# Another order of loading, casting and projecting the weights at the head of an attention and FFN kernel

## The edit

The loads, casts and projections of the head take another order. Wk comes first, cast by ScalarE into `wK`; x for chunks 2 and 3 gets buffers of its own. TensorE does the K blocks of the first two pairs before M, the first four of them k-strip by k-strip as the casts come. Wx is then cast by GpSimd, Ww by VectorE in column halves; M is formed in eight banks, all left halves first, each right half in the bank whose left half was evicted. Of the projections only Z0, Z1 and R0 to R3 stay ahead of slot 0; Z2, Z3 and R4 to R7 go into slot 0. GpSimd casts Wr, Wv and two strips of Wo, VectorE the other six strips of Wo inside slot 0. No dequantisation is left in slot 0; slots 12 to 14 have four instead of three. The broadcast loads of the scales go behind the Wo loads.

```diff
-PRE = ([("Z", i) for i in range(2)] + [("K", i) for i in range(4)] + [("Z", i) for i in range(2, 4)]
-       + [("K", i) for i in range(4, 8)] + [("R", i) for i in range(4)])
+PRE = [("K", i) for i in range(8)] + [("Z", i) for i in range(2)] + [("R", i) for i in range(4)]
 def slot_fill(s):
     p = s // 2 + 1
-    blks = [("V", 2 * s), ("V", 2 * s + 1)]
+    if s == 0:
+        blks = [("Z", 2), ("Z", 3), ("V", 0), ("V", 1), ("R", 6), ("R", 7)]
+    else:
+        blks = [("V", 2 * s), ("V", 2 * s + 1)]
     if 0 < s and s + 1 < NCH:
         blks += [("Z", 2 * s + 2), ("Z", 2 * s + 3)]
-    if 0 < s and p < NCH // 2:
+    if 1 < s and p < NCH // 2:
         blks += [("K" if s % 2 == 0 else "R", 4 * p + j) for j in range(4)]
+LEAD = [[("O", 2 * s - 2), ("O", 2 * s - 1)] if s else [("R", 4), ("R", 5)] for s in range(NCH)]
-DQ = [list(range(3 * s, 3 * s + 3)) for s in range(NCH)]
+DQ_N = [0] + [3] * 11 + [4] * 3 + [3]
+DQ = [list(range(sum(DQ_N[:s]), sum(DQ_N[:s + 1]))) for s in range(NCH)]
...
-    mbanks = [up[:, 0:512], up[:, 512:1024], op] + pb
+    mbanks = [up[:, 0:512], up[:, 512:1024], op, tb] + pb
...
     def sync_prog(e):
+        def ww_load(n):
+            h, j = n // 4, n % 4
+            r = 8 + n
+            if r - NRA < 8:
+                e.wait_ge(s_ck, r - NRA + 1)
+            else:
+                e.wait_ge(s_cw, r - NRA - 7)
+            e.dma_start(out=wsa[r % NRA][:, :].rearrange("q (a f) -> q a f", a=2),
+                        in_=Ww[256 * j:256 * (j + 1), 512 * h:512 * (h + 1)].rearrange(
+                            "(a q) f -> q a f", q=128)).then_inc(d_wa[r % NRA], 16)
+        def wb_load(n):
+            if n >= NRB:
+                e.wait_ge(s_cp, n - NRB + 1)
+            src = (WxT, Wr, Wv, Wo)[n // 8]
+            e.dma_start(out=wsb[n % NRB][:, :],
+                        in_=src[128 * (n % 8):128 * (n % 8 + 1), :]).then_inc(d_wb[n % NRB], 16)
+        for n in range(3):
+            wk_load(n)
+        x_load(2)
+        for n in range(3, 5):
+            wk_load(n)
+        x_load(3)
+        wk_load(5)
...
+        wk_load(6)
+        wk_load(7)
+        for j in range(4):
+            wb_load(2 * j)
+            ww_load(j)
+            wb_load(2 * j + 1)
+        for n in range(4, 8):
+            ww_load(n)
+        for n in range(8, 16):
+            wb_load(n)
+        x_load(4)
+        for n in range(16, 24):
+            wb_load(n)
+        x_load(5)
+        for n in range(24, 32):
+            wb_load(n)
+        e.wait_ge(d_scl, 32)
+        e.dma_start(out=sc1[:, :], in_=s1b_d.unsqueeze(1).broadcast_to(
+            [8, 16, 4096])).then_inc(d_sc, 16)
...
             if s == 0:
-                e.wait_ge(s_cp, 32)
+                e.wait_ge(s_cp, 26)
+                e.wait_ge(s_co, 6)
...
     def tensor_prog(e):
+        e.wait_ge(s_xnf, 2)
         for k in range(KSL):
-            e.wait_ge(s_cd, 2 * k + 2)
-            for m in range(7):
+            e.wait_ge(s_ck, k + 1)
+            for m in range(4):
+                for q in range(2):
+                    f0 = D * k + 128 * (2 * m + q)
+                    ins = e.matmul(pb[m][:, 256 * q:256 * (q + 1)], wK[:, f0:f0 + 128],
+                                   xn_fm[0][:, k, :], start=(k == 0 and q == 0),
+                                   stop=(k == KSL - 1), skip_group_check=True)
+                if k == KSL - 1:
+                    ins.then_inc(s_mm["K"], 1)
+            if k == 4:
+                tensor_xT(e, 2)
+        tensor_xT(e, 3)
+        for blk in PRE[4:8]:
+            tensor_block(e, blk)
+        for k in range(KSL):
+            e.wait_ge(s_cp, k + 1)
+            e.wait_ge(s_cw, k // 2 + 1)
+            for m in range(8):
+                if k == 0 and m == 3:
+                    e.wait_ge(s_xnf, 4)
+                if k == 0 and m >= 4:
+                    e.wait_ge(s_k, m + 1)
                 ins = e.matmul(mbanks[m], wO[:, D * k + 128 * m:D * k + 128 * (m + 1)],
                                wV[:, D * k:D * k + 512], start=(k == 0), stop=(k == KSL - 1),
                                skip_group_check=True)
...
+        for m in range(8):
+            e.wait_ge(s_Mev, m + 1)
             for k in range(KSL):
+                if m == 0:
+                    e.wait_ge(s_cw, 4 + k // 2 + 1)
+                ins = e.matmul(mbanks[m], wO[:, D * k + 128 * m:D * k + 128 * (m + 1)],
+                               wV[:, D * k + 512:D * k + 1024], start=(k == 0),
+                               stop=(k == KSL - 1), skip_group_check=True)
             ins.then_inc(s_Mmm, 1)
...
     def vector_slot(e, s):
+        def wo_cast(a, b):
+            for k in range(a, b):
+                r = 24 + k
+                e.wait_ge(d_wb[r % NRB], 16 * (r // NRB + 1))
+                e.tensor_copy(out=wO[:, D * k:D * (k + 1)], in_=wsb[r % NRB][:, :]).then_inc(s_co, 1)
...
         vector_pe(e, s, 0)
+        if s == 0:
+            e.wait_ge(s_Mmm, 16)
+            wo_cast(2, 5)
         fill(3)
         if s:
             vector_x2f(e, s - 1)
         vector_pe(e, s, 1)
-        dequant(2)
+        if s == 0:
+            wo_cast(5, 8)
+        dequant(3)
...
     def scalar_prog(e):
+        for n in range(8):
+            e.wait_ge(d_wa[n % NRA], 16 * (n // NRA + 1))
+            e.activation(out=wK[:, D * n:D * (n + 1)], in_=wsa[n % NRA][:, :],
+                         func=AF.Identity).then_inc(s_ck, 1)
+        for blk in PRE[:8]:
+            scalar_block(e, blk)
...
     def gpsimd_prog(e):
-        for n in range(32):
-            dst = (wK, wR, wV, wO)[n // 8]
+        for n in range(26):
+            dst = (wO, wR, wV, wO)[n // 8]
             k = n % 8
             if n == 16:
                 e.wait_ge(s_Mmm, 16)
                 gpsimd_xn(e, 4)
```

More of the change, by code:

```diff
@@ L71 @@
 FILL = [slot_fill(s) for s in range(NCH)]
+LEAD = [[("O", 2 * s - 2), ("O", 2 * s - 1)] if s else [("R", 4), ("R", 5)] for s in range(NCH)]
 ORDER = list(PRE)
 for _s in range(NCH):
-    if _s:
-        ORDER += [("O", 2 * _s - 2), ("O", 2 * _s - 1)]
+    ORDER += LEAD[_s]
     ORDER += [blk for pt in FILL[_s] for blk in pt]
@@ L189, in build @@
     xn2f = [sb(f"xn2f{i}", [128, D], BF16) for i in range(2)]
-    NRD, NRP = 6, 6
+    NRA, NRB = 6, 6
     at[0] = ebase
-    wsd = [sb(f"wsd{i}", [128, D], F32) for i in range(NRD)]
+    wsa = [sb(f"wsa{i}", [128, D], F32) for i in range(NRA)]
     assert at[0] <= eend
     at[0] = qbase
-    wsp = [sb(f"wsp{i}", [128, D], F32) for i in range(3)]
+    wsb = [sb(f"wsb{i}", [128, D], F32) for i in range(3)]
     at[0] = rbase
-    wsp += [sb(f"wsp{i + 3}", [128, D], F32) for i in range(3)]
-    bwf = zs[0][0:1, :]
+    wsb += [sb(f"wsb{i + 3}", [128, D], F32) for i in range(3)]
+    xq = [nc.alloc_sbuf_tensor_at(f"xq{i}", [128, D], F32, offset=nc.lookup_mloc(rfm[i]).addr)
+          for i in range(2)]
     at[0] = wbase
@@ L235, in sem @@
         return ctx.enter_context(nc.semaphore(name))
[L238 to L241, removed]
+    d_c0, d_const, d_bw, d_scl = sem("d_c0"), sem("d_const"), sem("d_bw"), sem("d_scl")
+    d_wa = [sem(f"d_wa{i}") for i in range(NRA)]
+    d_wb = [sem(f"d_wb{i}") for i in range(NRB)]
+    s_init, s_bw = sem("s_init"), sem("s_bw")
+    s_ck, s_cw, s_cp, s_co = sem("s_ck"), sem("s_cw"), sem("s_cp"), sem("s_co")
     s_Mmm, s_Mev = sem("s_Mmm"), sem("s_Mev")
     d_x = [sem("d_x0"), sem("d_x1")]
+    d_xq = [sem("d_xq0"), sem("d_xq1")]
     s_b1, s_v1, s_p1, s_xn, s_tx, s_xnf = (sem("s_b1"), sem("s_v1"), sem("s_p1"),
@@ L282, in build, with x_home, wk_load @@
     s_free = {"Z": s_sp, "K": s_k, "R": s_re, "V": s_v, "O": s_u}
+    def x_home(c):
+        if c in (2, 3):
+            return xq[c - 2], 1, d_xq[c - 2]
+        return xb[c % 2], (c // 2 if c >= 4 else 1), d_x[c % 2]
     def sync_prog(e):
         def x_load(c):
[L287 to L290, removed]
+            dst, _, done = x_home(c)
+            if c >= 4:
+                e.wait_ge(s_xn, 1 + (c - 4) if c < 6 else c - 1)
+            e.dma_start(out=dst[:, :], in_=x[L * c:L * (c + 1), :]).then_inc(done, 16)
+        def wk_load(n):
+            if n >= NRA:
+                e.wait_ge(s_ck, n - NRA + 1)
+            e.dma_start(out=wsa[n % NRA][:, :],
+                        in_=Wk[128 * n:128 * (n + 1), :]).then_inc(d_wa[n % NRA], 16)
+        def ww_load(n):
[14 more added lines that the diff above has]
+                        in_=src[128 * (n % 8):128 * (n % 8 + 1), :]).then_inc(d_wb[n % NRB], 16)
         x_load(0)
         x_load(1)
-        for dst, src in ((idn, c_ID), (gcol, gc), (bcol, bc), (cU, c_U), (msk, c_MSK),
-                         (g2col, g2c), (b2col, b2c), (b1col, b1c)):
+        for dst, src in ((idn, c_ID), (gcol, gc), (bcol, bc)):
+            e.dma_start(out=dst[:, :], in_=src).then_inc(d_c0, 16)
+        for n in range(3):
[5 more added lines that the diff above has]
+        wk_load(5)
```

(87 more changed lines are left out.)

## What the kernel has to compute

```python
# attn(xn): D = 1024, 16 heads of HS = 64
w = sigmoid(xn @ Wx @ Ww + bw); k = xn @ Wk; v = xn @ Wv; r = sigmoid(xn @ Wr)
def step(state, inp):
    kt, vt, wt, rt = inp
    state = (1.0 - wt)[..., None] * state + kt[..., None] * vt[..., None, :]
    return state, einsum('bhd,bhde->bhe', rt, state)
y = outs @ Wo

# ffn(h): hidden 4096; w1 and w2 are stored as int32 with a scale for each 128 rows
w1 = (fc1_q - 128) * fc1_scales;  w2 = (fc2_q - 128) * fc2_scales
z = silu(layernorm(h) @ w1 + b1) @ w2 + b2;  ffn = h + 0.5 * z

x = x + layernorm(attn(layernorm(layernorm(x))))
x = x + layernorm(ffn(layernorm(x)))
```

## Where the time went without the edit

| | before |
|---|---|
| device time, median of 3 runs (lowest to highest) | 980.9 us (980.45 to 982.78) |
| time of the profiled execution | 981.05 us |
| span of its slowest core (all cores) | 979.5 us (972.8 to 979.5) |
| TensorE busy | 888.2 us, 91% |
| VectorE, ScalarE, GpSimd busy | 435.5, 381.7, 270.1 us |
| mean granted TensorE clock, slowest core | 0.965 |
| share of the ended-last chain on TensorE, VectorE, DMA | 62%, 17%, 9% |

### Its profile

How to read it: one execution, slowest core, us unless ns; L and a number is a source line. 1 busy time by engine, 2 the same in 40 slices (tenths; PEclk the granted TensorE clock), 3 DMA queues, 4 the chain that set the end, 5 groups by cost and what they waited for, 6 DMA issues and landing times.

```text
span 979.5 us, 18387 instructions; the slowest of 8 cores (972.8 to 979.5 us)
## 1 busy us (share of the span) xinstructions
PE 888.2 (91%) x6280; PEld 470.6 (48%) x6280; DVE 435.5 (44%) x852; ACT 381.7 (39%) x609; POOL 270.1 (28%) x309
## 2 busy tenths in 40 slices
PE   2788299999999999999968999999999999999996
PEld 1256145666566555556534444444444444444442
DVE  5330376777777787766665343210132003310122
ACT  0236146575756656665732430134112430133111
POOL 2263432333333333322220004420042102420041
PEclk9999679999999999999977999999999999999998
DMA  8999733545554444437967991230021301210011
GB/s 225 326 312 235 266 128 125 173 153 157 167 169 153 151 157 150 149 109 245 266 232 247 307 294 48 86 87 1 1 87 43 86 1 43 86 43 1 1 65 43
DMA packets 56390, 137.60 MB, mean 140 GB/s; under 512 B 21962, under 2 KB 22090, under 8 KB 55148
## 3 DMA queue, kind: packets, MB, share of 16 engines
q1 hardware_dynamic: 56236, 136.29, 44.1%
q0 software_dynamic: 64, 0.13, 0.1%
HBM read 102.98 MB, written 33.69 MB: 140 GB/s over the span
## 4 chain that ended last, share of the span: by engine, by line
PE 62%; DVE 17%; DMA 9%; issue 5%; ACT 3%; POOL 1%; SPq 1%; DVEq 1%; ACTq 0%; POOLq 0%
PE pb L698 23%; PE up L679 15%; PE op L679 7%; PE pb L504 6%; PE pb L533 6%; DMA wsp<-Wo 3%; DVE xn_fm L763 3%; DVE ktil L793 2%; DVE bn L843 2%; DVE xr L838 2%; DVE pev L803 2%; DMA wsp<-Wk 2%; DMA wsp<-Wr 1%; PE up L560 1%; DMA wsp<-Wv 1%
## 5 line engine op out<-in xcount | busy, mean ns | idle before, releaser
L698 PE MATMUL pb<-fw,fh 128*128 128x512 bf16 x1024 | 221.7, 379 | 0.0
L679 PE MATMUL up<-fxn,fw 128*128 128x512 bf16 x688 | 157.7, 383 | 2.0 <-DVE fxn L922 2.0
L698 PEld LDWEIGHTS pb<-fw,fh 128*128 128x128 bf16 x1024 | 100.2, 98 | 120.8
L935 DVE SCALAR_TENSOR_TENSOR ft<-pb,ft 128x512 f32<-128x512 f32 x32 | 22.1, 691 | 242.3 <-PE pb L698 242.3
L679 PEld LDWEIGHTS up<-fxn,fw 128*128 128x128 bf16 x688 | 67.7, 98 | 84.5 <-issue 5.0
L1071 ACT ACTIVATE fh<-up,b1col 128x512 bf16<-128x512 f32 x86 | 59.1, 688 | 102.0 <-PE up L679 102.0
L1085 ACT ACTIVATE fo<-ft,rs 128x1024 f32<-128x1024 f32 x16 | 19.9, 1241 | 181.9 <-POOL rs L1198 181.9
L679 PE MATMUL op<-fxn,fw 128*128 128x512 bf16 x336 | 79.4, 379 | 0.0
L1014 ACT ACTIVATE Eb<-up 128x454 bf16<-128x454 f32 x128 | 63.1, 548 | 35.1 <-PE up L545 35.1
L1188 POOL TENSOR_SCALAR rs<-mv 128x1 f32<-128x1 f32 x16 | 4.1, 255 | 247.2 <-DVE mv L945 247.2
L533 PE MATMUL pb<-xn_fm,wR 128*128 128x256 bf16 x512 | 62.3, 277 | 0.0
(11 more groups left out here) (104 smaller groups left out, 1175.9 us busy)
## 6 DMA issues: line engine op xcount, KB each, us to landing
dqi<-q SPq DMA_DIRECT2D x58, 512.0 KB, 5.4
w_d<-dqw SPq DMA_DIRECT2D x48, 256.0 KB, 2.7
xb<-x SPq DMA_DIRECT2D x16, 512.0 KB, 3.9
xr<-x SPq DMA_DIRECT2D x16, 512.0 KB, 4.7
u_d<-xr SPq DMA_DIRECT2D x16, 512.0 KB, 6.0
fw<-w_d SPq DMA_DIRECT2D x4, 2048.0 KB, 11.6
fu<-u_d SPq DMA_DIRECT2D x16, 512.0 KB, 4.3
out<-fo SPq DMA_DIRECT2D x16, 512.0 KB, 2.9
```

The costliest lines, as they stand in the source:

```text
L679: ins = e.matmul(f1b[N % 3], fw1[:, c0:c0 + 128], fx[:, 512 * k:512 * (k + 1)], start=(k == 0), stop=(k == KSL - 1), skip_group_check=True)
L698: ins = e.matmul(pb[i % 4], fh[:, 512 * k + 128 * j:512 * k + 128 * (j + 1)], fw2[:, D * k + 512 * hf:D * k + 512 * (hf + 1)], start=(k == ...
L935: e.scalar_tensor_tensor(out=tl, in0=pb[i % 4], scalar=0.5, op0=ALU.mult, in1=tl, op1=ALU.add).then_inc(s_t, 1)
```

## Measured

Run time went down by 1.3%.

The kernel after takes 968.7 us (median of four runs) against 981.4 us of the kernel before on the same chip: ratio 0.987, 95% interval 0.9855 to 0.9885, faster by 12.7 us. In a second measurement it was 967.9 against 980.2 us, 0.988 (0.9865 to 0.9895).

What follows compares the result with a forecast made beforehand. Up to slot 1 the kernel was taken as bound by loading and casting six 4 MB weights, not by TensorE; 24 + 2 - 3 = 23 us gained gave 958 us, 8 in 10 between 949 and 969.

Steps and rivals of the forecast that it cites:

- an earlier slot 1: Head of the kernel: slot 1 starts about 24 us sooner than 129.08, and the gain should last through later stages.
- The cause of the gain: Slot 0: with its dequantisation taken out, nothing in the slot but its last steps depends on Wo.
- the projections should end near 77 us instead of about 95: Before slot 0: eight K blocks ahead of M fill TensorE's waits, 15 us in all; Z2 and Z3 move too.
- strongest counter-case: Head: K delays M until Wv and Wo casts start some 20 us late; slot 1 at 129, 984 us; slower: 0.03.
- Slot 0's length: Slot 0: as long as a full slot, about 27 us, less for the throttled clock, ending near 104 us.
- The term for R leaving slot 1: Slot 1: four R blocks leaving are worth 7.5 us of TensorE, of which 2 us were counted as gain.
- The dequantisations added to slots 12 to 14: Slots 12 to 14: three extra dequantisations at 1.22 us each and perhaps a store wait, 3 us lost.

## Afterwards

### Why the prediction was right in direction and nearly twice too large

The forecast was 958 us, a gain of 23: 24 from an earlier slot 1, 2 from the blocks leaving slot 1, less 3 for dequantisations moved to slots 12 to 14. Measured were 968.7 us, a gain of 12.7, at the upper edge of the stated range of 949 to 969.

**The cause of the gain was named rightly.** The prediction said that slot 0 was held by the first dequantisation, whose int32 strips may be loaded only after the last cast of Wo, and that without it slot 0 ends sooner. Before, slot 0 took 35.4 us (median of eight cores); with the dequantisation alone moved out of it, in the old order of weights, it took 26.0 us and the kernel was 7 us faster (ratio 0.993). With the weights moved and the dequantisation left in slot 0 the kernel was 3.6 us slower than before (1.0037), although slot 0 began 7.6 us sooner: TensorE then waited 14.8 us for VectorE's masks, which stood behind it. So the main cause of the measured 12.7 us is that slot 0 no longer waits for Wo through VectorE's dequantisation (11.2 us of TensorE's waits before); alone this gave 7 us. The other 5 us or so come with three edits that were only tried together: six Wo strips cast by VectorE, which ends the wait for GpSimd's casts (6.6 us before), Z2 and Z3 in slot 0, and the scale broadcasts behind Wo. How the 5 us divide among them is not shown. A kernel with all of this and the old loading order took 967.5 us, against 967.9 us of the full change on the same chip, so the new loading order and the moved R blocks added nothing that can be seen.

**The step that failed: "the projections should end near 77 us instead of about 95".** The prediction took away the 15 us of K blocks and the two Z blocks from the time between M and slot 0, left M's end where it was, and so had slot 1 start 24 us sooner. (The 95 were misread, too: before, the projections ended at 92.4 us on core 0.) The time between did shrink, from 30.6 to 12.4 us on the median core; but M itself ended at 71.7 instead of 60.7 us, slot 0 started at 84.1, on the slowest core at 89.1, and slot 1 started 15 us sooner on the median core. K ahead of M was not free. In four profiles of kernels with this head M ended at 69.4 to 71.7 us, 9 to 11 us late. Without seven of the eight Wk strips to load, M ended at 65.9: 3.5 to 6 us of the delay are bytes ahead of Wx and Ww, and the other 5 remain with TensorE busy from the second four K blocks (at 31.7 us on the slowest core) to the end of M; that they are the K blocks' own time is argued from this, not shown by a run without them. The prediction had a late M as its strongest counter-case, with 20 us; it was about half of that, and belonged into the sum.

**Slot 0's length was nearly right, in part by luck.** About 27 us were forecast, as for a slot full of TensorE's work; 28.5 were measured on the median core, 27.2 on the slowest, where TensorE was busy 22.0 us. The slot no longer waits for Wo. The first 15 us of it are ScalarE's in the chain that ended last, and ScalarE was busy 20.5 of the 27.2 us: R0 to R3, R4 and R5 take three activations each and stand ahead of most of the exponentials. With R4 to R7 in slot 1 again, ScalarE had 6.8 us less to do in slot 0, and the slot took 25.9 us, 2.6 us less; so ScalarE's work sets only part of the length.

**The term for R leaving slot 1 had the wrong sign.** Taking the blocks R4 to R7 out of slot 1 was counted as 2 us gained. Slot 1 did get 3.0 us shorter, but slot 0 holds those blocks now, and slot 2 grew by 2.0 us. With the blocks back in slot 1, the first three slots took 3.3 us less in sum and the kernel about 964 us (ratio 0.984; its interval overlaps that of the full change).

**The dequantisations added to slots 12 to 14 were charged 3 us and cost nothing.** They bring three waits for a store, 7.4 us in all on VectorE, yet the three slots took 73.9 us after 73.5 before.

**What the sum had no term for.** Slots 3 to 14 take 315.6 us after 311.5 before, at the same work but for the added dequantisations; with the dequantisations alone moved they take 312.2, so these are not the cause. Slots 5 and 11 are 1.5 to 2.1 us longer on the median core, with a granted clock of 0.94 on the slowest core where the slots beside them have 1.00. In medians: 15.0 us gained at the start of slot 1, 3.0 in slot 1, 2.0 lost in slot 2, 4.1 in slots 3 to 14, which leaves the 12 us seen at slot 15 and in the total.

### What to carry to other kernels

Before you count what a block saves where it leaves, follow what it displaces where it arrives: work and bytes put ahead of a producer delay it, and the saving is the difference. When a stage waits for a late load, look first for the one instruction that needs it and stands, in its engine's program, ahead of others that don't; moving that instruction was worth more here (7 us) than the reordering of the loads. An engine that fills holes with spare blocks also keeps its neighbour stages at speed, so taking such blocks away has to be charged to the stage after, too.

### What the runs showed of the hardware

In slots 1 and 2 the granted clock follows what TensorE did just before. In after, with the R blocks gone from slot 1, stretches of 4 us on core 0 (length, busy us of TensorE's matmuls and weight loads, VectorE, ScalarE and GpSimd, then granted clock, DMA share, GB/s):

```profile
128.00:132.00 4.00, 4.00 (x43) 1.93 (x43) 3.66 (x11) 1.97 (x5) 2.80 (x4) 1.00 0.02 4
132.00:136.00 4.00, 1.31 (x34) 0.93 (x34) 3.95 (x11) 2.93 (x4) 1.81 (x2) 0.82 0.62 197
136.00:140.00 4.00, 2.66 (x50) 2.11 (x48) 1.79 (x3) 0.60 (x1) 0.00 (x0) 0.50 0.00 0
140.00:144.00 4.00, 2.56 (x34) 1.94 (x35) 2.50 (x4) 1.62 (x2) 0.00 (x0) 0.50 0.49 133
144.00:148.00 4.00, 4.00 (x11) 1.49 (x10) 2.74 (x6) 0.99 (x2) 0.55 (x1) 0.50 0.74 264
```

TensorE is busy 1.31 of 4 us, the granted clock falls to 0.50 (1.2 of 2.4 GHz) and stays there through the end of slot 1 and into slot 2, whose first four us are full of work at half the clock. That is where slot 2's 2 us go; with the R blocks back in slot 1 the clock in slot 2 is 1.00. The Trainium skill (TensorE: Matmul & The Clock Gate, Part 1: The HAM clock gate) says that the array is throttled to half its clock by default and that activity lifts the throttle; these rows agree, with 0.50 as the lower level.

Not explained is a second kind of dip, in slots 5 and 11 of after, on all cores:

```profile
236.00:240.00 4.00, 4.00 (x54) 2.56 (x52) 4.00 (x12) 2.57 (x5) 3.83 (x5) 1.00 0.20 71
240.00:244.00 4.00, 2.75 (x63) 2.14 (x62) 2.65 (x6) 3.58 (x7) 0.52 (x1) 0.97 0.87 285
244.00:248.00 4.00, 4.00 (x34) 2.61 (x33) 3.94 (x4) 0.90 (x2) 0.00 (x0) 0.60 0.15 52
```

TensorE was busy 2.75 of 4 us, and full again in the next, in which the clock fell. The same part of slot 5 before, on core 0, shows that such a thin stretch does not always bring it:

```profile
254.00:258.00 4.00, 2.65 (x63) 2.08 (x62) 2.50 (x6) 3.58 (x7) 0.19 (x1) 1.00 0.92 279
258.00:262.00 4.00, 3.94 (x51) 3.27 (x49) 4.00 (x4) 2.09 (x5) 0.00 (x0) 1.00 0.13 49
```

Before, two of the eight cores had a slot 5 with the dip (28.6 us); in the kernel that loads Wx and Ww first, slots 5 and 8 had it on seven of the eight. What picks the slot stays open; it costs 1.5 to 2 us each time, and no run here tests it.
